# Inverse standard deviation of the layer norms moved from VectorE to GpSimd in the last two stages of a graph network

## The edit

The Newton steps go. GpSimd computes var + eps and raises it to -0.5 with a constant tile (two instructions of 128x4 for each norm), and VectorE keeps the statistics and the normalise pass. The norm is split in three calls, and VectorE does other work between the statistics and the normalise pass: in the tail, the statistics of both norms and then both normalise passes; in the encoder, the inverse sums between those of the first norm, and one join between those of the second, whose normalise pass now stands behind that join. On GpSimd the roots take places in its own order.

```diff
@@ -889,57 +889,49 @@
 class LayerNorm:
-    STEPS = 15
     EPS = 1e-5
-    MAGIC = 0x5F3759DF
-    def __init__(self, ctx, sems, nc, name):
+    def __init__(self, ctx, sems, nc, name, neg_half):
         def sb(what, shape, dt=F32):
             return ctx.enter_context(nc.sbuf_tensor(f"{what}_{name}", shape, dt))
-        self.nc = nc
-        self.stats, self.mean_var = sb("stats", [P, CH, 6]), sb("mean_var", [P, CH, 2])
-        self.var, self.inv, self.inv2 = sb("var", [P, CH]), sb("inv", [P, CH]), sb("inv2", [P, CH])
-        self.step, self.waits_passed = sems.new(f"norm_step_{name}"), sems.new(f"norm_waits_passed_{name}")
-    def emit(self, dve, n, y, out, done):
-        nc, v = self.nc, self.nc.vector
-        base = n * self.STEPS
+        self.nc, self.neg_half = nc, neg_half
+        self.stats_sb, self.mean_var = sb("stats", [P, CH, 6]), sb("mean_var", [P, CH, 2])
+        self.var, self.inv = sb("var", [P, CH]), sb("inv", [P, CH])
+        self.stats_done, self.aggr_done = sems.new(f"stats_done_{name}"), sems.new(f"aggr_done_{name}")
+        self.var_done, self.inv_done = sems.new(f"var_done_{name}"), sems.new(f"inv_done_{name}")
+        self.waits_passed = sems.new(f"norm_waits_passed_{name}")
+        self.pool_waits_passed = sems.new(f"norm_pool_waits_passed_{name}")
+    def take_stats(self, dve, n, y, applied):
+        v = self.nc.vector
         if not (isinstance(n, int) and n == 0):
-            dve.wait_ge(done, n)
-        var, inv, inv2 = self.var[:], self.inv[:], self.inv2[:]
+            dve.wait_ge(applied, n)
         for c in range(CH):
-            last = v.bn_stats(self.stats[:, c, :], y[:, c, :])
-        last.then_inc(self.step, 1)
-        dve.wait_ge(self.step, base + 1)
+            last = v.bn_stats(self.stats_sb[:, c, :], y[:, c, :])
+        last.then_inc(self.stats_done, 1)
+        dve.wait_ge(self.stats_done, n + 1)
         dve.sem_inc(self.waits_passed, 1)
         for c in range(CH):
-            last = v.bn_aggr(self.mean_var[:, c, :], self.stats[:, c, :])
-        last.then_inc(self.step, 1)
-        dve.wait_ge(self.step, base + 2)
-        v.tensor_scalar(var, self.mean_var[:, :, 1], self.EPS, None, ALU.add).then_inc(self.step, 1)
-        dve.wait_ge(self.step, base + 3)
-        v.tensor_scalar(inv2.bitcast(I32), var.bitcast(I32), 1, None, ALU.logical_shift_right).then_inc(self.step, 1)
-        dve.wait_ge(self.step, base + 4)
-        v.tensor_scalar(inv.bitcast(I32), inv2.bitcast(I32), -1.0, float(self.MAGIC), ALU.mult, ALU.add).then_inc(self.step, 1)
-        dve.wait_ge(self.step, base + 5)
-        for k in range(3):
-            v.tensor_tensor(inv2, inv, inv, ALU.mult).then_inc(self.step, 1)
-            dve.wait_ge(self.step, base + 6 + 3 * k)
-            v.scalar_tensor_tensor(out=inv2, in0=inv2, scalar=-0.5, in1=var, op0=ALU.mult, op1=ALU.mult).then_inc(self.step, 1)
-            dve.wait_ge(self.step, base + 7 + 3 * k)
-            v.scalar_tensor_tensor(out=inv, in0=inv2, scalar=1.5, in1=inv, op0=ALU.add, op1=ALU.mult).then_inc(self.step, 1)
-            dve.wait_ge(self.step, base + 8 + 3 * k)
+            last = v.bn_aggr(self.mean_var[:, c, :], self.stats_sb[:, c, :])
+        last.then_inc(self.aggr_done, 1)
+    def take_root(self, pool, n):
+        g = self.nc.gpsimd
+        pool.wait_ge(self.aggr_done, n + 1)
+        pool.sem_inc(self.pool_waits_passed, 1)
+        g.tensor_scalar(self.var[:], self.mean_var[:, :, 1], self.EPS, 1.0, ALU.add, ALU.mult).then_inc(self.var_done, 1)
+        pool.wait_ge(self.var_done, n + 1)
+        g.tensor_tensor(self.inv[:], self.var[:], self.neg_half[:], ALU.pow).then_inc(self.inv_done, 1)
+    def normalise(self, dve, n, y, out, applied):
+        dve.wait_ge(self.inv_done, n + 1)
         for c in range(CH):
-            last = v.tensor_scalar(out[:, c, :], y[:, c, :], self.mean_var[:, c, 0:1], self.inv[:, c:c + 1],
-                                   ALU.subtract, ALU.mult)
-            if c == 2:
-                last.then_inc(self.step, 1)
-        last.then_inc(done, 1)
+            last = self.nc.vector.tensor_scalar(out[:, c, :], y[:, c, :], self.mean_var[:, c, 0:1], self.inv[:, c:c + 1],
+                                                ALU.subtract, ALU.mult)
+        last.then_inc(applied, 1)
@@ -974,7 +966,8 @@
-        norm1, norm2 = LayerNorm(ctx, sems, nc, "t1"), LayerNorm(ctx, sems, nc, "t2")
+        neg_half = sb("t_neg_half", [P, CH])
+        norm1, norm2 = LayerNorm(ctx, sems, nc, "t1", neg_half), LayerNorm(ctx, sems, nc, "t2", neg_half)
@@ -1050,6 +1044,7 @@
         @block.gpsimd
+            nc.gpsimd.memset(neg_half[:], -0.5).then_inc(half_ready, 1)
@@ -1068,12 +1063,19 @@
             add_inputs(0, 0, 0)
             pool.wait_ge(w_in, 16 * 8)
             nc.gpsimd.tensor_tensor(beta1_b2[:], cols[:, 1:2], cols[:, 4:5], ALU.add).then_inc(bias_ready, 1)
+            pool.wait_ge(half_ready, 1)
+            norm1.take_root(pool, 0)
             add_inputs(1, 1, 0)
+            norm1.take_root(pool, 1)
             def step(b, p, m, f1=True, f2=True, b1=True, b2=True, b3=True):
                 if b2:
                     add_inputs(b + 2, p, m + 1)
+                    norm1.take_root(pool, b + 2)
+                if f1:
+                    norm2.take_root(pool, b - 1)
             batches(pool, step)
+            norm2.take_root(pool, B - 1)
@@ -1164,28 +1166,40 @@
         @block.vector
         def _(dve):
-            def first_norm(n):
+            def measure_first(n):
                 dve.wait_ge(res_ready, n + 1)
+                norm1.take_stats(dve, n, res, z1_ready)
+            def apply_first(n):
                 if not (isinstance(n, int) and n == 0):
                     dve.wait_ge(z1_turned, n)
-                norm1.emit(dve, n, res, z1, z1_ready)
-            def last_norm(n, p):
+                norm1.normalise(dve, n, res, z1, z1_ready)
+            def measure_last(n, p):
                 dve.wait_ge(y_done, n + 1)
+                norm2.take_stats(dve, n, y_ps[p], z2_ready)
+            def apply_last(n, p):
                 if not (isinstance(n, int) and n == 0):
                     dve.wait_ge(z2_turned, n)
-                norm2.emit(dve, n, y_ps[p], z2, z2_ready)
-            first_norm(0)
-            first_norm(1)
+                norm2.normalise(dve, n, y_ps[p], z2, z2_ready)
+            for n in range(2):
+                measure_first(n)
+                apply_first(n)
             def step(b, p, m, f1=True, f2=True, b1=True, b2=True, b3=True):
                 if b2:
-                    first_norm(b + 2)
+                    measure_first(b + 2)
                 if f1:
-                    last_norm(b - 1, 1 - p)
+                    measure_last(b - 1, 1 - p)
+                if b2:
+                    apply_first(b + 2)
+                if f1:
+                    apply_last(b - 1, 1 - p)
             batches(dve, step)
-            last_norm(B - 1, 1)
+            measure_last(B - 1, 1)
+            apply_last(B - 1, 1)
 def gat_encoder(nc, B, h_dram, neg_dram, weights, out, consts):
@@ -1245,7 +1259,8 @@
-        norm1, norm2 = LayerNorm(ctx, sems, nc, "g1"), LayerNorm(ctx, sems, nc, "g2")
+        neg_half = sb("neg_half", [P, CH])
+        norm1, norm2 = LayerNorm(ctx, sems, nc, "g1", neg_half), LayerNorm(ctx, sems, nc, "g2", neg_half)
@@ -1367,20 +1382,27 @@
                 nc.gpsimd.tensor_tensor(out_sb[:], scaled[:], b2_rows[:].rearrange("p (a d) -> p a d", a=1).broadcast_to([P, CH, D]),
                                         ALU.add).then_inc(out_ready, 1)
+            nc.gpsimd.memset(neg_half[:], -0.5).then_inc(half_ready, 1)
             scale_wh(0, 0)
             pool.wait_ge(w_in, 16 * 8)
             nc.gpsimd.tensor_tensor(b_ln1_ff2[:], cols[:, 1:2], cols[:, 2:3], ALU.add).then_inc(bias_ready, 1)
             scale_wh(1, 0)
+            pool.wait_ge(half_ready, 1)
             def step(b, f1=True, f2=True, b1=True, b2=True, b3=True):
+                if f1:
+                    norm1.take_root(pool, b - 1)
                 scale_wh(b, 1)
                 if f2:
+                    norm2.take_root(pool, b - 2)
                     affine(b - 2)
                 if b2:
                     scale_wh(b + 2, 0)
             batches(pool, step)
-            affine(B - 2)
-            affine(B - 1)
+            norm1.take_root(pool, B - 1)
+            for n in (B - 2, B - 1):
+                norm2.take_root(pool, n)
+                affine(n)
@@ -1591,17 +1613,23 @@
                     dve.wait_ge(whs_ready[l], n)
                 nc.vector.reciprocal(inv_sums[l][:], sums[l][:]).then_inc(inv_ready[l], 1)
-            def first_norm(n):
+            def measure_first(n):
                 dve.wait_ge(gathered[1], n + 1)
+                norm1.take_stats(dve, n, o_ps, z1_ready)
+            def apply_first(n):
                 if not (isinstance(n, int) and n == 0):
                     dve.wait_ge(z1_turned, n)
```

(27 more changed lines are left out.)

## The computation

```python
def _ln(x, g, b):
    m = x.mean(-1, keepdims=True)
    v = ((x - m) ** 2).mean(-1, keepdims=True)
    return (x - m) * jax.lax.rsqrt(v + EPS) * g + b      # EPS = 1e-5
...
# layer 0, after its attention: the stage called tail here
x = _ln(src + attn_out, g1, beta1)
ff = jax.nn.gelu(x @ W1 + b1, approximate=False) @ W2 + b2
return _ln(x + ff, g2, beta2)
...
# layer 1: the graph encoder
def _gat(h, adj, W, a, out_features):
    Wh = jnp.matmul(h, W)
    e = jax.nn.leaky_relu(jnp.matmul(Wh, a[:F]) + jnp.swapaxes(jnp.matmul(Wh, a[F:]), 1, 2), negative_slope=0.2)
    att = jax.nn.softmax(jnp.where(adj > 0, e, NEG), axis=1)
    return jnp.matmul(att, Wh)
h = _gat(_gat(x, adj, W1, a1), adj, W2, a2)
h = _layernorm(x + h, g_ln1, b_ln1)
ff = jnp.matmul(jax.nn.relu(jnp.matmul(h, w_ff1) + b_ff1), w_ff2) + b_ff2
return _layernorm(h + ff, g_ln2, b_ln2)
```

## Where the time went without the edit

| | before |
|---|---|
| median of 3 runs | 1389.66 us (1389.62 to 1391.1) |
| profiled execution, its own time | 1391.48 us |
| its span | 1389.7 us |
| PE / PEld busy | 1204.0 us (87%) / 602.4 us (43%) |
| DVE busy | 1117.4 us (80%) |
| ACT busy | 758.5 us (55%) |
| POOL busy | 618.3 us (44%) |
| mean granted TensorE clock | 0.965 of full speed |

### Profiler output for the unedited kernel

The page is one execution under the profiler, slowest core; times in us unless marked ns, Lnnn a source line. Parts: engine busy times, 40 slices in busy tenths (PEclk is TensorE's granted clock), DMA queues, the critical chain, the costliest instruction groups (busy, mean ns, idle before and its releaser), DMA issues. The chain is left out here.

```text
span 1389.7 us, 24516 instructions
## 1 busy us (share of the span) xinstructions
PE 1204.0 (87%) x7244; PEld 602.4 (43%) x7244; DVE 1117.4 (80%) x2938; ACT 758.5 (55%) x1129; POOL 618.3 (44%) x334
## 2 busy tenths in 40 slices
PE   5699999999999999999998749888569999999985
PEld 2133333333333333333332226566436767767664
DVE  2688888988898889888988448888458999999983
ACT  3265566656666665667565424444246665565641
POOL 4266766677666766676664432221001212212131
PEclk9999999999999999999999869999769999999998
DMA  4816534653465436543650031221223232222210
GB/s 107 141 39 130 84 90 84 128 83 91 83 128 83 95 79 128 83 98 79 119 84 24 16 99 66 76 75 38 80 87 92 77 99 91 75 83 83 69 47 24
DMA packets 88189, 115.85 MB, mean 83 GB/s; under 512 B 9664, under 2 KB 61248, under 8 KB 88128
## 3 DMA queue, kind: packets, MB, share of 16 engines
q1 hardware_dynamic: 88128, 115.12, 37.2%
HBM read 81.54 MB, written 33.55 MB: 83 GB/s over the span
## 5 line engine op out<-in xcount | busy, mean ns | idle before, releaser
L295 POOL TENSOR_TENSOR masked_f<-probs_f,maskT_f 128x1024 f32<-128x1024 f32 x128 | 309.1, 2419 | 218.6 <-ACT probs_f L389 190.4
L484 DVE TENSOR_REDUCE row_max_f<-nat_ps_f 128x1 f32<-128x512 f32 x512 | 325.4, 681 | 69.1 <-PE nat_ps_f L675 67.4
L389 ACT ACTIVATE probs_f<-st_ps_f 128x1024 f32<-128x1024 f32 x256 | 251.2, 1023 | 89.1 <-PE st_ps_f L688 87.8
L515 DVE TENSOR_TENSOR masked_f<-probs_f,maskT_f 128x1024 f32<-128x1024 f32 x128 | 233.0, 1820 | 5.6 <-issue 3.3
L675 PE MATMUL nat_ps_f<-k_stack_f,q_stack_f 96*128 96x512 bf16 x512 | 173.0, 397 | 55.7 <-DVE row_max_f L484 33.9
L675 PEld LDWEIGHTS nat_ps_f<-k_stack_f,q_stack_f 96*128 96x128 bf16 x512 | 40.1, 97 | 242.0 <-DVE row_max_f L484 172.9
L705 PE MATMUL out_ps_f<-masked_f,v_stat_f 128*32 128x512 f32 x1024 | 141.9, 604 | 2.1 <-POOL masked_f L295 2.0
L705 PE MATMUL out_ps_f<-probs_f,v_stat_f 128*32 128x512 f32 x1024 | 137.9, 611 | 0.5
L688 PE MATMUL st_ps_f<-q_stack_f,k_stack_f 99*128 99x512 bf16 x512 | 135.3, 383 | 0.4
L1415 ACT ACTIVATE g_E<-g_tm,g_neg_top 128x512 f32<-128x512 f32 x128 | 90.6, 710 | 80.0 <-DVE g_neg_top L1586 76.2
L277 POOL TENSOR_SCALAR adj_is_f<-adj_in_f 128x512 bf16<-128x512 int32 x64 | 124.1, 1941 | 5.1 <-DMA adj_in_f<-in_adj 5.1
(11 more groups left out here) (146 smaller groups left out, 1982.1 us busy)
## 6 DMA issues: line engine op xcount, KB each, us to landing
adj_in_f<-in_adj SPq DMA_DIRECT2D x16, 1024.0 KB, 5.5
g_neg<-neg SPq DMA_DIRECT2D x32, 512.0 KB, 3.6
part<-qk_part_f SPq DMA_DIRECT2D x16, 768.0 KB, 3.3
q_stack_f<-part SPq DMA_DIRECT2D x96, 128.0 KB, 6.6
k_stack_f<-part SPq DMA_DIRECT2D x96, 128.0 KB, 7.2
neg<-neg_out_f SPq DMA_DIRECT2D x16, 512.0 KB, 10.6
x_in_f<-in_x SPq DMA_DIRECT2D x16, 256.0 KB, 2.8
attn<-attn_sb_f SPq DMA_DIRECT2D x16, 256.0 KB, 2.1
```

The lines of the kernel that those rows point to most:

```text
L295: nc.gpsimd.tensor_tensor(masked[:, u % 2, 2:4, :], probs[:, u % 2, 2:4, :], maskT[p][:, 0, u % CH, :].rearrange("p (a n) -> p a n", a=1). ...
L389: nc.scalar.activation(probs[:, u % 2, 2 * pair:2 * pair + 2, :], st_ps[:, 2 * pair:2 * pair + 2, :], ACT.Exp, scale=SCALE).then_inc(exp_d ...
L484: nc.vector.tensor_reduce(row_max[:, g, k // 2, c:c + 1], nat_ps[:, j, :], AX_X, ALU.max).then_inc(nat_used, 1)
L515: nc.vector.tensor_tensor(masked[:, slot, 2 * pair:2 * pair + 2, :], probs[:, u % 2, 2 * pair:2 * pair + 2, :], maskT[p][:, r, u % CH, :]. ...
```

## Timing with the edit

New time over old: 0.9719, so faster.

The changed kernel took 1352.41 us (median of 4 runs, 1348.13 to 1354.29) against 1390.38 us for the kernel before, beside it (4 runs). The ratio is 0.9719, 95% interval 0.969 to 0.9747: 2.5 to 3.1% faster. The forecast was 1361 us with a range of 1353 to 1370.

A forecast was written before the change was run, and what follows sets the result against it. The prediction took VectorE's chain of two norms to bound the tail and TensorE to bound it afterwards and the encoder; gains of 17 (tail) + 5.5 (encoder) + 6 (fills and drains) = 28.5 us gave 1361 us, range 1353 to 1370.

The forecast's parts named there:

- the chain of two norms on VectorE: Tail: VectorE's two norms set the step of about 11 us; without 4.8 us of root TensorE, about 9.4, becomes the bound.
- TensorE's floor: Tail and encoder: TensorE's busy time, about 9.4 us a tail step and 20.8 of 21.2 in the encoder, bounds the gain.
- These two terms: TensorE's waits won back: about 17 us in the tail, 5 to 6 us (5.5 in the sum) in the encoder.
- the ends: Fill and drain: two norms in the tail, two in the encoder stand alone on the chain; 1.6 us each, 6 in all.
- 4.8 us of root: Tail and encoder: the root takes 2.4 us of VectorE per norm, so 4.8 us leave it per step.
- The cost of the power: GpSimd's root: 0.8 us estimated for both instructions with two crossings, from 0.19 us for a small GpSimd instruction.
- the late gain-and-bias passes: Encoder: these passes (2.6 us) start behind the join, ahead of the scaling; little of it expected to be felt.
- The forecast's slow case: Tail: a GpSimd power of some 5 us makes the cycle about 14.4 us, kernel near 1425 us; slower 0.04 overall.

## Looking back

### Why the prediction was right in its mechanism and too small in its size

**The main cause.** VectorE was the engine that set the step in the tail and in the encoder (nearly all of the tail's steps, and the encoder's from the fifth on), and it now is not. Its work fell and both steps shrank to what TensorE needs when it never waits: the tail from 11.03 to 8.78 us a step (22.5 us in ten steps), the encoder from 21.08 to 20.34 us (9.6 us in thirteen). The median fell from 1390.38 to 1352.41 us. With one Newton step in place of three, on VectorE and in the old order, the kernel took 1345.56 us with the same 8.78 and 20.34 us. So it is the time given back that counts, and neither GpSimd's power nor the order as such. This part of the prediction, that the chain of two norms on VectorE bounds the tail and that TensorE becomes the bound, held.

**The step that failed: TensorE's floor.** The prediction took TensorE's busy time (about 9.4 us in a tail step of 11) for the shortest step, and its measured waits (17.3 us in the tail, 6.7 in the encoder) for all that could be won. Both were too pessimistic. In the ten steady tail steps of the kernel before the profile counts 17.3 us of waits, and the steps still shrank by 22.5. The other 5 us were booked as busy, for the most part in this way: a group of matmuls that is followed by a wait counts the end of its last one, which overlaps with the next group when there is one. Eight matmuls of the feed-forward with a wait behind them counted 3.69 us (at 910.14 us), and without a wait the next group starts 3.44 us after them (839.08 - 835.64, below). The kernel before showed the true floor in its own fill, where VectorE was not yet late. TensorE's rows of that step, before the change:

```profile
835.64 3.60 PE L1153 MATMUL t_ff_ps<-t_yT,t_w 128*128 128x512 f32 x8
839.08 0.60 PE L1118 MATMUL t_z_ps<-ident_f,t_z 128*128 128x128 f32 x4
...
843.98 0.60 PE L1118 MATMUL t_z_ps<-ident_f,t_z 128*128 128x128 f32 x4
844.42 1.02 PE L1153 MATMUL t_ff_ps<-t_yT,t_w 128*128 128x512 f32 x2
```

From one first matmul to the next it is 844.42 - 835.64 = 8.78 us, the step of the changed kernel to the hundredth. In the encoder the first full steps of the kernel before took 20.47 us each (1077.18 to 1138.59 us for three, on TensorE's turns of z1), and the later ones about 21.4. Read so, ten tail steps at 11.03 - 8.78 and thirteen encoder steps at 21.08 - 20.34 give 32 us, where the prediction had 17 + 5.5 = 22.5. These two terms were too small by 9.6 us, and that is the miss: the forecast of 1361 us came out at 1352.4, since the ends gave some 2.6 us more than was forecast and the unchanged work ahead of the tail took 3.5 us longer. The Trainium skill says in its page "Perfetto Trace Analysis", section "Identifying the Most-Contended Engine", that the share of time in which matmuls are busy is a poor measure of how near TensorE is to its limit, because pipelined matmuls look smaller in a trace. The trace agrees that the measure is poor, but here it erred the other way: 9.4 us busy in 11 stood for 8.78 us of work.

**A stall that the prediction did not see.** The prediction took 4.8 us of root off VectorE's tail step, 2.4 for each of two norms. In fact the second norm's root held VectorE for 3.4 us (926.68 to 930.12), so nearer 5.8 us left the step, and 1.1 us of it were no work: GpSimd's pass over 128x512 held up one small root instruction in each tail step, 1.22 us in place of 0.17. With that pass cut to 128x4 and all of VectorE's work in place, the tail step was 9.95 us and the kernel took 1376.5 us against 1390.7 beside it. So two Newton steps, 1.18 us less work, were already enough for 8.78 us a step (1351.75 us), as no root instruction was held in its steady steps. The change has no root on VectorE for GpSimd to hold, so this did not alter its result, but it explains why a quarter of the saved time would have done.

**The cost of the power: wrong, and almost without effect.** The prediction put GpSimd's root with its two crossings at 0.8 us; the power alone takes 1.03 us, and the whole 1.59 us, against 2.4 us for the twelve instructions. That gives 0.8 us for a norm that stands on the chain alone, not 1.6. In steady steps other work covers it. The stages' ends still gave about what was forecast, 3.7 us in the tail (26.2 - 22.5) and 4.9 in the encoder (14.5 - 9.6) against 3 and 3, but they gave it differently: those marks also hold the last steps in which VectorE still set the pace. One end became longer: up to the tail's first turn it is now 17.3 us, not 16.2. GpSimd waits for all weights before it takes the first root, so the normalise pass starts 2.40 us after the statistics, no sooner than before (2.42), and then GpSimd's next pass over SBUF stretches it. Before and after:

```profile
812.43 0.38 DVE L921 BATCH_NORM_AGGREGATE mean_var_t<-stats_t 128x2 f32<-128x6 f32 x4
815.23 1.11 DVE L938 TENSOR_SCALAR t_z<-t_res,mean_var_t,inv_t 128x128 f32<-128x128 f32 x4
...
816.04 0.38 DVE L916 BATCH_NORM_AGGREGATE mean_var_t<-stats_t 128x2 f32<-128x6 f32 x4
817.17 0.19 POOL L1065 TENSOR_TENSOR t_beta_b<-t_cols 128x1 f32<-128x1 f32 x1 [2.19 <-DMA t_w<-in_L_gnn_W]
817.45 0.20 POOL L924 TENSOR_SCALAR var_t<-mean_var_t 128x4 f32<-128x4 f32 x1
818.82 2.13 DVE L932 TENSOR_SCALAR t_z<-t_res,mean_var_t,inv_t 128x128 f32<-128x128 f32 x4 [2.40 <-POOL inv_t L926]
819.35 1.26 POOL L1055 TENSOR_TENSOR t_x_bo<-t_x,t_bo 128x512 f32<-128x512 f32 x1 [0.57 <-DMA t_attn<-attn]
```

**The new order: right that it does no harm in a step.** In the tail it is needed once GpSimd takes the root. With GpSimd's root and the old order, statistics, two roots and two residual passes closed a loop of 9.7 us over GpSimd, above TensorE's 8.78, and the stage took 183.9 us, not 177.2. The kernel's time, 1354.77 us, does not set it apart from the changed kernel's, as unchanged work ahead of the tail took 6.5 us less in that run. In the encoder the old order gave the same 20.34 us a step, so that the late gain-and-bias passes are not felt, as predicted. With the new order but the root left on VectorE the kernel took 1439.91 us, 3.6% more than before: GpSimd's passes then fell beside three root instructions of each encoder step and held them for 2.6 us in all (step 23.68 us). The forecast's slow case, a power of several us, did not come.

**What stays open.** The work ahead of the tail, which no edit touches, took 797.2 to 804.0 us in the seven traces, and an encoder that was left unchanged took 382.5 us in one and 386.0 in another, nearly all of it in its fill and drain. So of the measured 38 us the 32 of the steady steps stand clear of this spread, and the few us at the ends do not. One Newton step on VectorE ended 5 us below what the change's ratio gives (3.2 us of it in the tail, 2.7 in the encoder, by the stage marks). In the tail 2.8 of the 3.2 us lie ahead of the first turn (14.5 us against 17.3), where the changed kernel has the late first root and the stretched normalise pass; that was not tested by itself, and the encoder's part was not followed.

### What to carry to other kernels

When an engine that sets the step is relieved, the step falls to the next engine's floor, and no further. Read that floor from start to start in steps where the other engine was never waited for (the fill often has some), and not from busy time or the sum of waits. And before moving work off an engine, look for instructions of one form whose mean is far above their median: here a quarter of the relief (two Newton steps in place of three, about 1.2 of 4.8 us a step) bought the same steady steps, and one pass of GpSimd out of the way gave 11 of the 38 us with no work taken off VectorE.

### What the runs showed of the hardware

A pass of GpSimd over 128x512 values in SBUF can hold up VectorE's smallest instructions for as long as it runs: 128x4 instructions of 0.16 to 0.17 us that began inside such a pass took 0.85 to 1.29 us, and each of the 86 in these traces ended within 0.03 us of the pass's end. They were integer shift and multiply-add, the addition of eps, and products. The tail's first normalise pass, from SBUF, was stretched in the same way, 2.13 us for four in place of 1.12 (its row is above, at 818.82 us).

The normalise pass from PSUM was not (1.37 us beside GpSimd's pass at 903 us of the run with the old order), nor were bn_stats from PSUM and bn_aggr from SBUF (0.89 us for four and 0.38 us for four, beside the pass at 925.5 us of the kernel before). The reciprocal of 128x4 values was not held either: it took 0.18 us inside such passes in the encoder of the changed kernel. Nor did GpSimd's power on 128x4 values hold the normalise pass from SBUF: 13 of its 128x128 pieces that began 0.03 to 0.19 us into one of 1.0 to 1.1 us took 0.34 us each.

The Trainium skill has the rule in its page "SBUF — State Buffer", section "Who interferes with whom": a VectorE instruction in a two-port mode, or one with two SBUF inputs against a GpSimd instruction that reads SBUF, shares a port pair with GpSimd, and whoever comes second waits for the other's whole instruction. By that rule, the trace agrees for GpSimd's 128x512 passes, with VectorE as the one that came second: what was stretched are instructions with two SBUF inputs and tensor_scalar instructions from SBUF to SBUF (if these ran in such a mode, which no row shows); what was not are statistics and a reciprocal with one SBUF input, and passes that read PSUM. The power also reads SBUF and by the rule would have held the normalise pass; the traces show that it did not (0.34 us a piece), and they decide.

GpSimd's power on 128x4 values takes 1.03 us, where its addition of the same shape takes 0.19.
